# Graph attention with layer norm on one core: yT and V from seven block products in place of eight

## The chip, the core and the metric

One core of a Trainium2 chip runs the whole program. The metric is the device time of one execution in microseconds, lower is better; the time of a kernel is the median of its runs.

## The reference

For each of 128 batches, x is 128 nodes by 512 features, and adj is a 128 by 128 matrix of edges, about one in eight set.

```python
output = einsum('bni,io->bno', x, weight)
q = einsum('bni,io->bno', x, wq)
k = einsum('bni,io->bno', x, wk)
alpha = einsum('bno,bmo->bnm', q, k)
alpha = maximum(alpha, 0.0) * (adj != 0)
alpha = softmax(alpha, axis=1)
y = x + einsum('bnm,bmo->bno', alpha, output)
return (y - mean(y)) / sqrt(var(y) + 1e-5)      # over the last axis
```

All is float32.

## The kernel before, in words

Every matrix product is made three times in a reduced-precision float32 form (F32R, one pass each): an operand is split into a high part (a cast to F32R on ScalarE) and a low part (the whole minus the high part, on VectorE), and hi x hi, hi x lo and lo x hi are added up in PSUM. alpha is x M x^T with M = wq wk^T, made once at the start (L229 to L238). The host hands x over twice, once as it is (x) and once transposed in chunks of 128 features (xt).

The 128 batches go through in 32 groups of four. For a group, TensorE makes (L249 to L314):

1. yT = M^T x^T (L254 to L266): 4 output chunks x 4 chunks of the contraction x 3 terms, 48 matmuls of 512 columns (four batches side by side), each output chunk into a bank of its own;
2. the attention product of the group before (`attend`, L240): 12 matmuls of 512;
3. V = x W and alpha = x y of each batch together (`multiply`, L283), with the chunks of xT as weights: W and the batch's slice of y stand side by side, 640 columns, cut into two moving operands of 320 (`head`, `tail`): 4 batches x 4 chunks x 3 terms x 2 halves, 96 matmuls of 320.

The other engines follow in orders written out by hand, one program per engine with semaphores. ScalarE (L395) casts the high parts of xT, y and V, takes the exponential and normalises (`normalise`, L386: scale and bias by pointers). VectorE (L573) makes the low parts (`split`, L447), masks (L485), makes the softmax's max, shift, sum and quotient (L509 to L530), the residual and the layer norm's statistics (L538 to L571). GpSimd (L630) has only the root and the offset of the layer norm, two instructions of 128x4 per group. SP (L179) issues all steady loads and stores. The last group (L305) is cut finer so that its softmax and norm end early.

## Time and profile before

| | |
|---|---|
| median of 3 runs | 915.95 us (915.66 to 916.23) |
| span of the profiled execution | 913.9 us |
| around the span, median less span | 2.05 us |
| instructions | 13368 |
| TensorE busy, matmuls | 903.1 us (99%), 5056 |
| VectorE busy | 586.9 us (64%) |
| ScalarE busy | 354.3 us (39%) |
| GpSimd busy | 45.3 us (5%) |
| moved by DMA | 112.31 MB, 123 GB/s over the span |

The span runs from the first to the last instruction of the profiled execution; the time of a run has some 2 us more around it. PE is TensorE's matmul row, PEld its weight loads, DVE VectorE, ACT ScalarE, POOL GpSimd, SP the engine that issues DMAs. Matmuls are pipelined: one is shown from its start to its modelled end and so overlaps the next one; the distance of two starts is what each costs.

### The profile page before, as it was taken

Reading aid. Unit: us, or ns where it says so; the run is one execution under the profiler, and the core shown is the slowest. Engines: PE = TensorE matmul, PEld = TensorE weight load, DVE = VectorE, ACT = ScalarE, POOL = GpSimd, SP = SyncE. Lnnn points to the kernel's source line nnn. Section 1 sums busy time; section 2 is a strip of 40 time slices with the busy share of each in tenths; the row PEclk is TensorE's granted clock in tenths of the full one; section 3 lists DMA queues with packets and bytes.
Section 4 is the critical chain, followed back from the end, with each engine's and each line's share of the span. In section 5 each row is a group of like instructions: output and inputs, shape, how many; then the busy total and the mean of one; then the engine's idle time right before and its main releaser. Section 6 shows DMA issues by size and latency. Waiting matters only on the chain.

```text
span 913.9 us, 13368 instructions
## 1 busy us (share of the span) xinstructions
PE 903.1 (99%) x5056; PEld 821.5 (90%) x5056; DVE 586.9 (64%) x1258; ACT 354.3 (39%) x601; POOL 45.3 (5%) x74
## 2 busy tenths in 40 slices
PE   9999999999999999999999999999999999999995
PEld 6998899998899988899988999988999988999885
DVE  5567656677566676566676566675665765666757
ACT  6333343333443343443333433334433434433324
POOL 0000000000000000000000000000000000000001
PEclk9999999999999999999999999999999999999998
DMA  9123333223332223432233431234332344422122
GB/s 340 51 85 123 149 149 124 73 104 147 149 149 102 93 103 149 149 145 79 111 112 149 149 139 62 109 137 149 149 111 84 103 149 149 149 85 110 57 93 92
DMA packets 44344, 112.31 MB, mean 123 GB/s; under 512 B 2224, under 2 KB 2224, under 8 KB 40112
## 3 DMA queue, kind: packets, MB, share of 16 engines
q1 hardware_dynamic: 44048, 111.68, 32.8%
q10 hardware_dynamic: 288, 0.52, 0.1%
q8 instruction: 5, 0.08, 0.0%
q14 instruction: 3, 0.02, 0.0%
HBM read 78.64 MB, written 33.55 MB: 123 GB/s over the span
## 4 chain that ended last, share of the span: by engine, by line
PE 96%; DVE 2%; ACT 0%; DMA 0%; issue 0%; POOL 0%; POOLq 0%
PE pair L292 48%; PE pair L264 38%; PE pair L245 9%; PE pair L235 1%; DVE stats L546 1%; DVE x_in L541 1%; DMA wqt_raw<-in_wqt 0%; DVE v_lo L449 0%; ACT x_in L390 0%; DVE row_max L513 0%; DVE prob L529 0%; DVE shifted L518 0%; DVE masked L488 0%; DVE row_sum L525 0%; DVE mean_gap L559 0%
## 5 line engine op out<-in xcount | busy, mean ns | idle before, releaser
L449 DVE TENSOR_TENSOR v_lo<-pair,v_hi 128x512 fp32r<-128x512 f32 (+2 forms) x132 | 89.1, 675 | 209.1 <-ACT v_hi L374 207.4
L264 PE MATMUL pair<-xt_lo,m_hi 128*128 128x512 f32 x512 | 199.6, 390 | 0.0
L264 PE MATMUL pair<-xt_hi,m_hi 128*128 128x512 f32 x512 | 199.5, 390 | 0.0
L264 PE MATMUL pair<-xt_hi,m_lo 128*128 128x512 f32 x512 | 199.2, 389 | 0.0
L374 ACT CAST v_hi<-pair 128x512 fp32r<-128x512 f32 x124 | 72.1, 582 | 308.8 <-PE pair L292 308.8
L292 PE MATMUL pair<-wy_hi,xt_lo 128*128 128x320 f32 x512 | 158.2, 309 | 0.0
L292 PE MATMUL pair<-w_hi,xt_lo 128*128 128x320 f32 x512 | 158.2, 309 | 0.0
L292 PE MATMUL pair<-w_lo,xt_hi 128*128 128x320 f32 x512 | 158.2, 309 | 0.0
L292 PE MATMUL pair<-wy_lo,xt_hi 128*128 128x320 f32 x512 | 158.2, 309 | 0.0
L292 PE MATMUL pair<-wy_hi,xt_hi 128*128 128x320 f32 x512 | 158.2, 309 | 0.0
L292 PE MATMUL pair<-w_hi,xt_hi 128*128 128x320 f32 x512 | 158.1, 309 | 0.0
L449 DVE TENSOR_TENSOR wy_lo<-pair,wy_hi 128x512 fp32r<-128x512 f32 x128 | 88.4, 692 | 94.8 <-ACT wy_hi L368 94.8
L368 ACT CAST wy_hi<-pair 128x512 fp32r<-128x512 f32 x128 | 75.4, 589 | 173.3 <-PE pair L264 173.3
L390 ACT ACTIVATE x_in<-x_in,offset,rstd 128x512 f32<-128x512 f32 x128 | 97.4, 808 | 56.1 <-POOL offset L642 56.1
L264 PEld LDWEIGHTS pair<-xt_hi,m_lo 128*128 128x128 f32 x512 | 96.1, 188 | 20.2
L264 PEld LDWEIGHTS pair<-xt_hi,m_hi 128*128 128x128 f32 x512 | 96.1, 188 | 19.2
L264 PEld LDWEIGHTS pair<-xt_lo,m_hi 128*128 128x128 f32 x512 | 96.1, 188 | 18.8
L292 PEld LDWEIGHTS pair<-w_hi,xt_hi 128*128 128x128 f32 x512 | 96.1, 188 | 1.3
L292 PEld LDWEIGHTS pair<-wy_hi,xt_hi 128*128 128x128 f32 x512 | 96.1, 188 | 1.2
L292 PEld LDWEIGHTS pair<-w_lo,xt_hi 128*128 128x128 f32 x512 | 96.1, 188 | 0.1
L292 PEld LDWEIGHTS pair<-wy_lo,xt_hi 128*128 128x128 f32 x512 | 96.1, 188 | 0.0
L292 PEld LDWEIGHTS pair<-w_hi,xt_lo 128*128 128x128 f32 x512 | 96.1, 188 | 0.0
(58 smaller groups left out, 990.7 us busy)
## 6 DMA issues: line engine op xcount, KB each, us to landing
xt_in<-in_xt SPq DMA_DIRECT2D x32, 1024.0 KB, 6.8
x_in<-in_x SPq DMA_DIRECT2D x32, 1024.0 KB, 5.3
out_y<-x_in SPq DMA_DIRECT2D x31, 1024.0 KB, 4.3
adj_in<-in_adjt SPq DMA_DIRECT2D x32, 256.0 KB, 4.9
wqt_raw<-in_wqt SPq DMA_DIRECT2D x4, 256.0 KB, 5.5
w_raw<-in_w SPq DMA_DIRECT2D x1, 1024.0 KB, 10.6
wkt_raw<-in_wkt ACTq DMA_DIRECT2D x2, 256.0 KB, 4.1
wkt_raw<-in_wkt SPq DMA_DIRECT2D x2, 256.0 KB, 6.5
```

What stands on the lines that cost most here:

```text
L235: last = nc.tensor.matmul(bank[4 + i], q[:, o, c], k[:, o, :], start=o == n == 0, stop=o == chunks - 1 and n == len(terms) - 1)
L245: last = nc.tensor.matmul(attended(last_one, b), p[:, c], v[:, b, :], start=n == 0, stop=n == len(terms) - 1)
L264: last = nc.tensor.matmul(bank[j], m[:, i, c], t[:, i, :], start=i == n == 0, stop=i == chunks - 1 and n == len(terms) - 1)
L292: last = nc.tensor.matmul(to, t[:, i, b * P:(b + 1) * P], wy, start=i == n == 0, stop=i == chunks - 1 and n == 2)
L368: nc.scalar.copy(wy_hi[:, j, :, w_tail:half], bank[j].rearrange("p (b n) -> p b n", b=G)).then_inc(y_hi_done, 1)
L374: nc.scalar.copy(v_hi[:, b, :], v_of[b]).then_inc(v_hi_done, 1)
L390: last = nc.scalar.activation(result[s][:, b, :], x_in[s][:, b, :], ACT.Identity, bias=offset[:, b:b + 1], scale=rstd[:, b:b + 1])
L449: return nc.vector.tensor_tensor(lo, whole, hi.bitcast(F32), ALU.subtract)
L541: nc.vector.tensor_tensor(x_in[s][:, b, :], attended(last_one, b), x_in[s][:, b, :], ALU.add).then_inc(residual_done, 1)
L546: nc.vector.bn_stats(stats[:, b, :], x_in[s][:, b, :]).then_inc(stats_done, 1)
```

## The change

The work goes in pairs of batches (64 "halves" of a loop round of four pairs, q counts pairs). x of a pair is a two-by-two block matrix, rows by batch, columns by half of the features: A11, A12 (batch 0), A21, A22 (batch 1), each 128 nodes by 256 features. M and W are cut into two by two blocks of 256 by 256. Both yT and V are then made by Winograd's form of Strassen's scheme: sums S1 = A21 + A22, S2 = S1 - A11, S3 = A11 - A21 and S4 = A12 - S2 of x's blocks (GpSimd, `sums`), four such sums of M's and of W's blocks once at the start, seven products A11, S2, S1, S3, A12, A22, S4, and seven additions per result (VectorE, `y_u2_add` and its like, from PSUM and SBUF).

A product is 2 chunks x 3 terms (`product`). For y it has 256 columns, two pairs side by side, and is made once per half for each of two output chunks j; for V it has 256 columns, and in four of the seven products (A11, A12, A22, S1) the needed columns of y stand beside the block of W, 384 columns, which gives alpha as well: batch 0's is the sum of A11's and A12's parts, batch 1's of S1's and A22's.

TensorE's program alternates products of V of pair q with products of y of pair q + 2, so that what a product of one needs from the other engines is made beside a product of the other. y's blocks must pass through additions, a cast and a low part before V's products use them as moving operands, in two slots of one tile (wy_hi, wy_lo), one slot for each pair of a quad; the second slot may be written when the A22 product of the odd half has read it. GpSimd takes over the block sums, the low parts of S1 to S4, the difference y_d, most of y's low parts, and a 0/1 mask from adj (`keep`). The layer norm's statistics go from VectorE's bn_stats to accumulator outputs: the residual's sum on VectorE, a sum of squares on ScalarE (`square`). The softmax's sum is an accumulator output of the exponential. Before the loop, all of M's and W's blocks are combined and split, and ScalarE, GpSimd and SP wait for all of it; a first half(-1, 2) and half(-1, 3) make y alone. The host cuts xt into the four blocks.

The core of the diff follows (what goes is the kernel above from L170 on, except for the first product M). First the seven products and TensorE's half, in which u is q + 2:

```diff
+PRODUCTS = (A11, S2, S1, S3, A12, A22, S4)
...
+            def product(to, left, right, opens):
+                (l_hi, l_lo), (r_hi, r_lo) = left, right
+                for c in range(2):
+                    for n, (lt, rt) in enumerate([(l_hi, r_hi), (l_hi, r_lo), (l_lo, r_hi)]):
+                        last = nc.tensor.matmul(to, lt[:, c, :], rt[:, c, :], start=opens and c == n == 0,
...
+            def half(r, k):
+                if has_v:
...
+                    pe.wait_ge(y_c11_lo, q - slot + 2)
...
+                    v_product(A11, slot, s, v_a, opens=True)
+                if has_y:
...
+                    y_product(A11, j, s_next, y_a, opens=True)
...
+                    v_product(S2, slot, s, v_b, opens=True)
...
+                    y_product(S2, j, s_next, y_b, opens=True)
+                if has_v:
+                    if after_v:
+                        pe.wait_ge(v_c12, q)
+                    pe.wait_ge(y_lo_done, (q - slot) * 2 + 3)
+                    v_product(S1, slot, s, v_c, opens=True)
...
+                    pe.wait_ge(v_u2, q + 1)
+                    v_product(S3, slot, s, v_b)
...
+                    pe.wait_ge(y_lo_done, (q - slot) * 2 + 4)
+                    v_product(A12, slot, s, v_a)
...
+                if there(r, k - 1):
+                    attend(r, k - 1)
...
+                    v_product(A22, slot, s, v_b)
...
+                    y_product(A22, j, s_next, y_b)
...
+                    v_product(S4, slot, s, v_c)
...
+                    y_product(S4, j, s_next, y_c)
```

Two of ScalarE's casts of y:

```diff
+            def y_hi_second_slot(r, k):
+                u = r * 4 + k
+                if there(r, k - 1):
+                    act.wait_ge(v_done, (u - 1) * EACH + NTH[A22])
+                nc.scalar.copy(wy_hi[:, 0:4, 0, 3 * P:BANK], yt[0][:, 0:4, P:HALF]).then_inc(y_hi_done, 1)
+            def y_hi_d_c21(r, k):
+                u = r * 4 + k
+                act.wait_ge(y_d, u + 1)
+                for n in (2, 3):
+                    last = nc.scalar.copy(both_slots(wy_hi[:, n, 1, :]), each_pair(yt[1][:, n, :]))
+                last.then_inc(y_hi_done, 1)
```

GpSimd's half:

```diff
+            def half(r, k):
+                j = k % 2
+                if there(r, k):
+                    edges_here(r, k)
+                if there(r, k + 1):
+                    y_diff(r, k + 1)
+                if there(r, k):
+                    keep(r, k)
+                if j == 0 and there(r, k):
+                    y_lo_d_c21(r, k + 1)
+                    y_lo_c12(r, k + 1)
+                if j == 1 and there(r, k + 1):
+                    y_lo_first_slot(r, k + 1)
+                if there(r, k - 2):
+                    root(r, k - 2)
+                if there(r, k + 4):
+                    x_lo_part(r, k + 4, S1, S4, 2)
+                if there(r, k + 5):
+                    sums(r, k + 5)
+                if j == 1 and there(r, k + 1):
+                    y_lo_second_slot(r, k + 1)
+                if there(r, k + 4):
+                    x_lo_part(r, k + 4, S4, S4 + 1, 4)
```

The host's blocks:

```diff
+    halves = x.reshape(pairs, 2, nodes, 2, 2, P).transpose(0, 5, 1, 3, 4, 2)
+    quarters = np.stack([halves[:, :, 1, 0], halves[:, :, 0, 0], halves[:, :, 0, 1], halves[:, :, 1, 1]], axis=2)
```

ScalarE's half casts, in this order: y's low second chunk (even halves), the rest of V of the pair before, first copies of V and y, A11 of x four pairs ahead, the exponential, a copy of alpha, the high part of the probabilities, `square`, S1 to S3 of x, C11 of V and y, `normalise`, A12 and A22 of x, the second slot (odd halves), S4. VectorE's goes through the additions in the order in which TensorE's products end, with the low parts of x, V and C11 of y, the mask, the reciprocal, the low part of the probabilities and the residual between them.

## Rows read from the trace of the kernel before

**Rows 1.** The page: span, busy time and instructions by engine, granted clock in 40 slices.

```profile
span 913.9 us, 13368 instructions
...
PE 903.1 (99%) x5056; PEld 821.5 (90%) x5056; DVE 586.9 (64%) x1258; ACT 354.3 (39%) x601; POOL 45.3 (5%) x74
...
PEclk9999999999999999999999999999999999999998
```

**Rows 2.** The chain that ended last, in time: start us, us, what; one steady group.

```profile
18.02 10.88 PE pair L264 x48
...
84.30 14.07 PE pair L292 x96
98.37 10.90 PE pair L264 x48
109.28 2.72 PE pair L245 x12
```

**Rows 3.** Busy time by engine in one group: window, its length, PE, PEld, DVE, ACT, POOL.

```profile
98.37:126.07 27.70, 27.70 (x158) 25.34 (x157) 17.83 (x38) 10.64 (x18) 1.33 (x2) 1.00 0.33 123
```

**Rows 4.** Matmuls in order of time: start us, us, engine, line, operands.

```profile
111.61 0.39 PE L245 MATMUL pair<-v_hi,p_lo 128*128 128x512 f32 x1
111.83 0.30 PE L292 MATMUL pair<-w_hi,xt_hi 128*128 128x320 f32 x1
111.98 0.31 PE L292 MATMUL pair<-wy_hi,xt_hi 128*128 128x320 f32 x1
```

**Rows 5.** Weight loads in order of time, around a wait in the last group.

```profile
897.93 0.19 PEld L245 LDWEIGHTS pair<-v_hi,p_hi 128*128 128x128 f32 x1
898.04 0.19 PEld L245 LDWEIGHTS pair<-v_lo,p_hi 128*128 128x128 f32 x1
```

**Rows 6.** Groups of VectorE instructions by form: busy us, mean ns, idle before.

```profile
L449 DVE TENSOR_TENSOR xt_lo<-xt_in,xt_hi 128x512 fp32r<-128x512 f32 x128 | 82.1, 683 | 1.2 <-ACT xt_hi L340 1.2
...
L449 DVE TENSOR_TENSOR wy_lo<-w_raw,wy_hi 128x768 fp32r<-128x768 f32 x4 | 3.6, 952 | 0.0
...
L449 DVE TENSOR_TENSOR p_lo<-prob,p_hi 128x256 fp32r<-128x256 f32 x2 | 0.8, 422 | 0.1
```

**Rows 7.** VectorE and ScalarE in order of time: two instructions of 512 in a row.

```profile
98.89 1.14 ACT L340 CAST xt_hi<-xt_in 128x512 fp32r<-128x512 f32 x2
...
107.82 1.28 DVE L449 TENSOR_TENSOR xt_lo<-xt_in,xt_hi 128x512 fp32r<-128x512 f32 x2
```

**Rows 8.** Groups of ScalarE instructions by form.

```profile
L390 ACT ACTIVATE x_in<-x_in,offset,rstd 128x512 f32<-128x512 f32 x128 | 97.4, 808 | 56.1 <-POOL offset L642 56.1
...
L340 ACT CAST xt_hi<-xt_in 128x512 fp32r<-128x512 f32 x128 | 75.7, 618 | 1.3 <-DMA xt_in<-in_xt 1.3
...
L329 ACT ACTIVATE ignored<-minus_half 128x4 f32<-128x4 f32 x1 | 0.2, 205 | 0.0
```

**Rows 9.** Groups of GpSimd instructions by form.

```profile
L640 POOL TENSOR_TENSOR rstd<-var_eps,minus_half 128x2 f32<-128x2 f32 x1 | 0.7, 702 | 11.7 <-DVE var_eps L570 11.7
L633 POOL MEMSET zeros<- 128x512 bf16 x1 | 0.5, 525 | 0.0
...
L642 POOL TENSOR_TENSOR offset<-minus_mean,rstd 128x2 f32<-128x2 f32 x1 | 0.2, 192 | 0.1
```

**Rows 10.** A handover from VectorE to GpSimd, in order of time.

```profile
116.13 0.16 DVE L570 TENSOR_TENSOR var_eps<-square_term,gap_term 128x4 f32<-128x4 f32 x1
...
116.37 1.01 POOL L640 TENSOR_TENSOR rstd<-var_eps,minus_half 128x4 f32<-128x4 f32 x1 [26.22 <-DVE var_eps L570]
```

**Rows 11.** The start on ScalarE: M copied out of PSUM.

```profile
16.01 2.63 ACT L347 CAST m_hi<-pair 128x512 fp32r<-128x512 f32 x4 [1.43 <-PE pair L235]
```

**Rows 12.** The end: the last attention matmul and the last normalisation.

```profile
905.99 0.40 PE L245 MATMUL pair<-v_hi,p_lo 128*128 128x512 f32 x1
...
910.59 0.81 ACT L390 ACTIVATE x_in<-x_in,offset,rstd 128x512 f32<-128x512 f32 x1 [1.37 <-POOL offset L642]
```

**Rows 13.** DMA issues by size: the store of two batches, us to landing.

```profile
out_y<-x_in SPq DMA_DIRECT2D x1, 512.0 KB, 2.8
```

More of the change, by code:

```diff
@@ L219, in _ @@
+            for k in range(4):
+                half(rounds - 2, k)
+            for k in range(4):
+                half(rounds - 1, k)
+            half(rounds, 0)
+            half(rounds, 1)
+            for s in range(4):
+                sp.wait_ge(stored[s], rounds * 16)
         @block.tensor
         def _(pe):
+            def product(to, left, right, opens):
[3 more added lines that the diff above has]
+                        last = nc.tensor.matmul(to, lt[:, c, :], rt[:, c, :], start=opens and c == n == 0,
+                                                stop=c == 1 and n == 2, skip_group_check=not opens)
+                return last
@@ L316, in _ @@
-            group(0, 0, first=True)
-            with pe.Fori(0, groups // 2 - 1) as r:
-                group(r * 2 + 1, 1)
-                group(r * 2 + 2, 0)
-            group(last_group, 1, last_one=True)
+            half(-1, 2)
+            half(-1, 3)
+            for k in range(4):
+                half(0, k)
+            with pe.Fori(1, rounds - 2) as r:
+                for k in range(4):
+                    half(r, k)
+            for k in range(4):
+                half(rounds - 2, k)
@@ L424, in _ @@
-            group(0, 0, 1, first=True)
-            with act.Fori(0, groups // 2 - 1) as r:
-                group(r * 2 + 1, 1, r + 2)
-                group(r * 2 + 2, 0, r + 2)
-            group(last_group, 1, 0, last=True)
-            for b in range(3):
-                split_v_tail(last_group, b)
-            exponent(groups, *softmax_parts[0])
-            split_v_tail(last_group, 3)
-            normalise(last_group, 0, 0, 2, ends=False)
-            split_p(groups, *softmax_parts[0])
@@ L445, in _, with low, add @@
+            with act.Fori(1, rounds - 2) as r:
+                for k in range(4):
+                    half(r, k)
+            for k in range(4):
+                half(rounds - 2, k)
+            for k in range(4):
+                half(rounds - 1, k)
+            half(rounds, 0)
+            half(rounds, 1)
         @block.vector
         def _(dve):
-            def split(lo, whole, hi):
+            def low(lo, whole, hi):
                 return nc.vector.tensor_tensor(lo, whole, hi.bitcast(F32), ALU.subtract)
-            def split_xt(g, s, i):
-                dve.wait_ge(xt_hi_done, g * chunks + i + 1)
-                split(xt_lo[s][:, i, :], xt_in[s][:, i, :], xt_hi[s][:, i, :]).then_inc(xt_split, 1)
+            def add(to, one, other):
+                return nc.vector.tensor_tensor(to, one, other, ALU.add)
@@ new lines, in _ @@
+            pool.wait_ge(w_hi_done, 5)
+            low(wr_lo[:, 0:2, :, :], wt[:, 2:4, :, :], wr_hi[:, 0:2, :, :]).then_inc(w_split, 1)
+            pool.wait_ge(half_set, 1)
+            sums(0, 2)
+            half(-1, 2)
+            half(-1, 3)
+            for k in range(4):
+                half(0, k)
+            with pool.Fori(1, rounds - 2) as r:
+                for k in range(4):
+                    half(r, k)
+            for k in range(4):
+                half(rounds - 2, k)
+            for k in range(4):
+                half(rounds - 1, k)
@@ L650 @@
+            half(rounds, 0)
+            half(rounds, 1)
 def kernel(x, adj, L0_gnn_weight, L0_gnn_wq, L0_gnn_wk):
```

1089 lines of the change are left out of this document (673 added, 416 removed).

## The prediction

> **What bounds the kernel now.** I read the page's busy shares first, then the chain that ended last, then one steady group by engine, then single instructions. TensorE is busy 99% of the span and its granted clock is full, 2.4 GHz, in all but the last of 40 slices [rows 1]. The chain runs through TensorE alone: each group of four batches is 10.90 us of yT products (48 matmuls of 512 columns), 2.72 us of attention (12 of 512) and 14.07 us of V with alpha (96 of 320) [rows 2], 27.70 us in all, 32 times. In such a group VectorE works 17.83 us, ScalarE 10.64 and GpSimd 1.33 of 27.70 [rows 3]. So time falls if TensorE gets fewer columns, and only as long as three engines that now have room carry what the seven-product scheme adds.
>
> **TensorE, step by step.** 2.72/12 is 226.7 ns for 512 columns and 14.07/96 is 146.6 ns for 320 [rows 2]; single starts agree (0.22 and 0.15 us apart) [rows 4]. The difference is 0.417 ns per column, one column per cycle at 2.4 GHz, plus a fixed 13 ns. By that a 256-column matmul takes 120 ns and a 384-column one 173 ns. No row is shorter than 320 columns. Upper bound: 146.6 ns, should the weight load that stands before each matmul set a floor there. What speaks against it: where a load had to wait, the next load started 0.11 us later (897.93 and 898.04), when the first one's matmul went in [rows 5]; so a load needs about 0.11 us, just under 0.12. I take 120 ns.
>
> A half (two batches) then holds 42 yT matmuls of 256 columns (5.04 us), 24 V matmuls of 384 and 18 of 256 (4.16 + 2.16 us) and 6 attention matmuls of 512 (1.36 us): 12.72 us. Before, two batches took 13.85. The ideal gain is 1.13 us a half, 72 us over 64 halves; at 146.6 ns the half takes 14.3 us and the gain is a loss.
>
> **What the other engines get, per half.** VectorE's two sets of Winograd additions, splits, softmax and residual are 26 instructions with 6464 elements per partition. From 422, 683 and 952 ns for 256, 512 and 768 elements an element costs 1.04 ns [rows 6], and two in a row of 512 end after 1.28 us, so a further one costs some 65 ns beyond its elements [rows 7]: 6.7 + 1.7 us, and some 0.5 us for seven that wait for their predecessor: 8.9 us. ScalarE has 21 instructions with 7104 elements: 0.83 ns each and 0.1 us per instruction (two casts of 512 in 1.14 us [rows 7]), and about 0.1 us per pointer operand (808 against 618 ns with two pointers [rows 8]), 9.0 us. Its four accumulator outputs are in no row: nothing as the low end, one more small instruction of 205 ns each [rows 8] as the high end; 0.4 us taken. Both stay under 12.72, covered by TensorE, and cost nothing while they are on time.
>
> GpSimd is the open term. It gets the sums of blocks of x (four additions of 256), the low parts of S1 to S4 (768 and 256), the difference for y (256), the edge mask (256), the low parts of most of y (832 on average) and the two root operations: 3392 elements in 10.5 instructions, and the root. The trace shows no wide arithmetic there. Low end: the memset, 525 ns for 512 elements, 1.03 ns each with one stream [rows 9]. High end: three streams (two inputs, one output), each as dear, 3.1 ns. I take two streams, 2.05 ns, between the ends because an addition has two inputs where the memset has none. With 0.15 us fixed (192 ns for the two-element product) and 1.0 us for the root (702 + 192 ns and a handover) [rows 9] a half is 6.95 + 1.6 + 1.0 = 9.5 us; the ends are 6.1 and 13.1. The Trainium skill (GPSIMD Engine Reference, "Performance versus the Vector engine") gives 4497 ns for an addition of 2048 elements, 2.2 ns each; by it the half would be 10.1 us.
>
> **The handover that is late first.** The new program puts waits between nearly all products. Most have a product of the other stream between them and their producer. One has not: the S1 product of V in each even half waits for the low parts of y's second half. Its chain starts when the A22 product of V of the odd half before ends, since only then may the slot be overwritten: ScalarE copies 512 (0.62 us), GpSimd splits 512 (1.20), splits S4 of x (0.68), makes the y difference (0.68), ScalarE copies 2 x 256 (0.72), GpSimd splits 2 x 256 (1.35); five handovers of 0.08 us (116.29 to 116.37 [rows 10]) make it 5.65 us. TensorE covers it with A22, S4, A11 and S2 of y and S4, A11, S2 of V: 4 x 0.72 + 0.72 + 1.04 + 0.72 = 5.36 us. So 0.3 us are open in every pair of halves; at the low price the chain is 4.1 us and hidden, at the high one 7.2 us and the wait 1.9. What queues in front counts too: GpSimd's program is a fixed order, and it comes from the block sums, which wait for a load that SP issues only when the previous low parts are done, and VectorE's y addition stands behind its residual. One further instruction of 0.4 to 0.7 us ahead in either queue adds as much. I take 0.8 us per pair. Behind TensorE's wait stands all that follows on TensorE; the other engines gain slack from it.
>
> SP issues loads per two batches rather than four, of the same bytes in all, with the x load four buffers behind; TensorE's product waits keep it out of the way. I cost it at nothing; a 512 KB transfer lands in 2.8 us [rows 13], and the cover is most of a half.
>
> **Head and tail.** Until the yT products start, 18.0 us stay [rows 2]. Then M must be copied out (four copies in 2.6 us now [rows 11]), combined and split before the first product, and ScalarE, VectorE and GpSimd finish all of M's and W's parts before they serve the first products: on VectorE 14 instructions of 512 elements at 0.6 us from about 21 us on, on GpSimd two splits of 1024 elements (2.25 us each) after ScalarE's casts, to 32 us, and the third set of block sums. The first yT half so ends near 36 us, the second (7 more products with nothing of V between) near 42.5. Then 62 full halves; two more of V alone, 2 x (6.32 + 1.36) and some 1.5 us of waits: 17 us. Behind the last product: addition, cast, split, attention, residual, square, variance, root, normalise, store: 0.4 + 0.85 + 0.95 + 1.36 + 1.5 + 1.7 + 0.5 + 1.1 + 1.5 + 2.8, 12.7 us, against 7.9 us now from the last attention matmul at 905.99 to the end at 913.9 [rows 12].
>
> **Sum.** 42.5 + 62 x 12.72 + 17 + 12.7 = 860.8 us; 31 pairs x 0.8 = 24.8: a span of 885.6. The span of before is 913.9 [rows 1], its median run 915.95, so 2.05 us lie around it: 888 us, 28 less than the median. The own range of this case, with 0.3 to 1.5 us open per pair: 872 to 910.
>
> **Rivals.** Two ends of the same chain and two other bounds.
>
> Handover hidden (0.24): GpSimd near the memset's price. Then TensorE never waits: 863 us, 855 to 872 with the head's uncertainty. For it: GpSimd sits 95% idle now; against: one instruction more in front opens it.
>
> GpSimd and VectorE take turns (0.25), the case that ends slower. Each half VectorE runs six instructions with both inputs in SBUF (768 + 512 + 256 + 2 x 128 for splits, 128 for the mask), 2.9 us by [rows 6]. If these and GpSimd's cannot run together, GpSimd's half is 9.5 + 2.9 and about 1.5 us in which its ordered queue waits for ScalarE's casts: 13.9 us, and 62 x 13.9 plus the 74 us of head, tail and surroundings is 936. It decides from 13.6 us a half on, where the sum meets 916. For it: GpSimd's mid price leaves only 3.2 us of 12.72. Against: a smaller element price frees as much. No row shows the two together, since GpSimd has 45 us of work in the whole span [rows 1]. The Trainium skill (SBUF — State Buffer, "Who interferes with whom") says that a VectorE instruction with two SBUF inputs and a GpSimd instruction that reads SBUF share one port under an exclusive lock and the second to come waits for the whole of the first; by that rule this rival's mechanism holds, and the trace of before can neither confirm nor deny it.
>
> Short matmuls no cheaper (0.05): 60 of the 90 at 146.6 ns, a half of 14.3 us, 62 x 14.3 + 76 = 963. Against: the 0.11 us load [rows 5].
>
> No difference to be told (0.04): the losses in the handovers eat just the 1.13 us. That the change does not do what it says is no rival: the matmuls per two batches are 7 x 6 twice and 6, and the columns go from 30720 to 27648.
>
> **How the numbers follow.** The forecast has 0.42. A measurement of this kernel can tell 0.2%, 1.8 us, from no change. Faster: 0.42 + 0.24 = 0.66; slower 0.25 + 0.05 = 0.30; same 0.04. The range from 856 to 945 leaves out the short-matmul rival, the dearest part of the turn-taking and a sliver below.
>
> **What would show it.** Right: matmuls of 256 columns 0.12 us apart, TensorE's busy time down to some 820 to 850 us of its span, VectorE and ScalarE near 75%, GpSimd at 75 to 85%, and TensorE's longest total wait on a GpSimd split of y (the low parts), once per pair of halves, 0.3 to 1.5 us. Hidden: no such wait. Turn-taking: VectorE's two-input splits much longer than 1.04 ns per element plus 0.15 us, GpSimd over 95% busy and TensorE's waits on it in both halves. Wrong altogether: TensorE waiting on ScalarE or VectorE most, which would mean that I under-counted accumulator outputs or the waits between their own instructions.

## The result and the profile after

The changed kernel takes 1028.58 us (median of 4 runs, 1028.42 to 1029.99) against 916.0 for the kernel before in the same measurement: a ratio of 1.1234, 95% interval 1.1218 to 1.125. It is 112.6 us slower; 28 us faster was forecast, with a range that ended at 945. The profiled run has a span of 1026.9 us.

First the page of the changed kernel: busy times, the granted clock in 40 slices, and the chain that ended last by engine.

```profile
PE 886.8 (86%) x5824; PEld 856.1 (83%) x5824; DVE 698.1 (68%) x1818; ACT 632.1 (62%) x1626; POOL 732.8 (71%) x808
...
PEclk9689999999999999999999999999999999999997
...
PE 49%; POOL 27%; issue 11%; ACT 7%; DVE 1%; POOLq 1%; ACTq 0%
```

TensorE is busy 86% of the span and no longer 99% [rows 1]; the chain runs half through TensorE and 27% through GpSimd, where [rows 2] showed TensorE alone. The clock row shows nines, as before, but a nine is anything from 90% up: the mean granted clock of the run is 0.935, and 0.996 in the kernel before. So time is lost in two forms: TensorE waits, and it runs slower. The view of waits names the first form (what waited, for what, us in total, times, longest):

```profile
POOL rstd L907 <- DVE var_eps L740: 170.9, 64, 7.0
...
PE bank L220 <- POOL wy_lo L839: 107.6, 32, 6.2
```

TensorE has one wait that repeats: 32 times, 3.36 us each on average (the first, at the start, is 6.2; from the third to the thirtieth they are 3.3 and 3.4 by turns), on GpSimd's low part of y. It is the place that the prediction named, the S1 product of V in the even half. Everything else that TensorE waits for happens once.

One such wait, end to end, in the steady part. The lines are of the timeline (start, duration, engine, instruction, in brackets the idle time before it and what ended it), TensorE first, then ScalarE, VectorE and GpSimd:

```profile
504.46 0.33 PE L220 MATMUL bank<-wy_hi,xo_lo 128*128 128x384 f32 x1
...
513.52 0.44 PE L220 MATMUL bank<-wy_hi,xo_hi 128*128 128x384 f32 x1 [3.42 <-POOL wy_lo L839]
504.83 0.62 ACT L393 CAST xo_hi<-raw 128x512 fp32r<-128x512 f32 x1 [0.64 <-PE bank L220]
505.36 0.62 ACT L433 CAST wy_hi<-yt 128x512 fp32r<-128x512 f32 x1
505.86 0.42 DVE L605 TENSOR_TENSOR yt<-bank,yt 128x256 f32<-128x256 f32 x1
511.83 1.05 DVE L602 TENSOR_TENSOR v_lo<-vt,v_hi 128x768 fp32r<-128x768 f32 x1 [3.75 <-ACT v_hi L465]
501.56 0.72 POOL L907 TENSOR_TENSOR rstd<-var_eps,minus_half 128x2 f32<-128x2 f32 x1 [0.65 <-DVE var_eps L740]
...
506.61 1.08 POOL L851 TENSOR_TENSOR raw<-raw 128x256 f32<-128x256 f32 x1
507.66 1.28 POOL L839 TENSOR_TENSOR wy_lo<-yt,wy_hi 128x512 fp32r<-128x512 f32 x1
508.91 0.72 POOL L839 TENSOR_TENSOR xo_lo<-raw,xo_hi 128x256 fp32r<-128x256 f32 x1
509.60 0.72 POOL L864 TENSOR_TENSOR yt<-yt 128x256 f32<-128x256 f32 x1
510.29 1.07 POOL L899 TENSOR_SCALAR kept<-adj_in 128x256 f32<-128x256 int32 x1
511.35 0.72 POOL L839 TENSOR_TENSOR wy_lo<-yt,wy_hi 128x256 fp32r<-128x256 f32 x1
512.03 1.44 POOL L839 TENSOR_TENSOR wy_lo<-yt,wy_hi 128x256 fp32r<-128x256 f32 x1
```

The A22 product of the odd half ends where its last matmul of 384 columns is through, at about 504.64. ScalarE first takes a cast of x that waited for the same product (504.83), and begins the cast of y's second slot at 505.36. That ends at 505.98, but GpSimd, which has not been idle since 501.56, is in its block sums until 507.66. From there on GpSimd does six instructions in one piece, to 513.47, and S1 of V starts at 513.52, 8.9 us behind A22. TensorE's own work covers 5.5 of these (513.52 less the wait of 3.42 is 510.10).

The second form of loss, in windows of one us after the wait that ended at 482.98 (PE, PEld, DVE, ACT and POOL busy, then the granted clock, then DMA):

```profile
484.00:485.00 1.00, 1.00 (x8) 1.00 (x7) 0.00 (x0) 0.67 (x3) 0.00 (x0) 0.72 0.00 0
485.00:486.00 1.00, 1.00 (x6) 1.00 (x6) 0.62 (x2) 1.00 (x4) 0.00 (x0) 0.50 0.00 0
486.00:487.00 1.00, 1.00 (x6) 1.00 (x6) 0.33 (x1) 0.93 (x3) 0.00 (x0) 0.50 0.00 0
487.00:488.00 1.00, 1.00 (x7) 1.00 (x6) 0.64 (x4) 0.50 (x1) 0.21 (x1) 0.57 0.00 0
```

One to five us after TensorE resumes, the granted clock is 0.72, 0.50, 0.50 and 0.57: half speed is 1.2 GHz. From 488 to 489 it is back at 1.00. The mean granted clock is 0.94 to 0.96 in each of the 200 us stretches from 100 us on, so this goes on through the whole run. It does not follow every wait: behind 28 of the 32 the clock falls to half for some 3.4 us, and behind four not at all. The wait shown above, of 3.42 us up to 513.52, is one of these four:

```profile
516.00:517.00 1.00, 1.00 (x11) 1.00 (x10) 0.96 (x4) 1.00 (x4) 0.00 (x0) 1.00 0.00 0
```

Where the clock falls, it costs about 1.5 us (next section).

What was right is seen in the same trace: matmuls of 256 columns start 0.12 us apart.

```profile
492.68 0.28 PE L220 MATMUL bank<-wr_hi,xo_hi 128*128 128x256 f32 x1
492.80 0.28 PE L220 MATMUL bank<-wr_lo,xo_hi 128*128 128x256 f32 x1
```

### The profile page after: what moved, and what is told of

Its sections match the earlier page's. It is cut to its first block, busy times and chain, and to the rows that moved or that the text cites. A ratio compares the mean times of both kernels' runs of the same rounds, so it can differ in the third digit from the quotient of the medians.

```text
span 1026.9 us, 20061 instructions
## 1 busy us (share of the span) xinstructions
PE 886.8 (86%) x5824; PEld 856.1 (83%) x5824; DVE 698.1 (68%) x1818; ACT 632.1 (62%) x1626; POOL 732.8 (71%) x808
## 4 chain that ended last, share of the span: by engine, by line
PE 49%; POOL 27%; issue 11%; ACT 7%; DVE 1%; POOLq 1%; ACTq 0%
PE bank L220 45%; POOL wy_lo L839 11%; PE bank L341 5%; ACT squares L497 4%; POOL xo_lo L839 3%; POOL kept L899 3%; POOL raw L849 2%; POOL raw L846 2%; POOL yt L864 2%; POOL rstd L907 2%; ACT p_hi L490 1%; ACT wy_hi L426 1%; POOL raw L847 1%; DVE var_eps L740 1%; POOL raw L851 0%
## 5 line engine op out<-in xcount | busy, mean ns | idle before, releaser
L220 PE MATMUL bank<-xo_hi,m_hi 128*128 128x256 f32 x896 | 262.5, 293 | 17.5 <-DVE m_lo L602 9.5
L220 PE MATMUL bank<-wy_hi,xo_hi 128*128 128x384 f32 x512 | 180.9, 353 | 108.6 <-POOL wy_lo L839 107.6
L220 PE MATMUL bank<-xo_lo,m_hi 128*128 128x256 f32 x896 | 262.4, 293 | 0.0
L220 PE MATMUL bank<-xo_hi,m_lo 128*128 128x256 f32 x896 | 262.2, 293 | 0.0
L220 PEld LDWEIGHTS bank<-xo_hi,m_hi 128*128 128x128 f32 x896 | 180.0, 201 | 18.2 <-issue 18.1
L220 PEld LDWEIGHTS bank<-xo_hi,m_lo 128*128 128x128 f32 x896 | 179.8, 201 | 0.0
L220 PEld LDWEIGHTS bank<-xo_lo,m_hi 128*128 128x128 f32 x896 | 179.8, 201 | 0.0
L220 PE MATMUL bank<-wy_hi,xo_lo 128*128 128x384 f32 x512 | 179.1, 350 | 0.0
L839 POOL TENSOR_TENSOR xo_lo<-raw,xo_hi 128x768 fp32r<-128x768 f32 x124 | 171.2, 1381 | 9.6 <-ACT xo_hi L386 4.6
L220 PE MATMUL bank<-wy_lo,xo_hi 128*128 128x384 f32 x512 | 177.6, 347 | 0.0
L907 POOL TENSOR_TENSOR rstd<-var_eps,minus_half 128x2 f32<-128x2 f32 x64 | 46.0, 719 | 170.9 <-DVE var_eps L740 170.9
```

Of the source, the lines that this page charges most:

```text
L220: last = nc.tensor.matmul(to, lt[:, c, :], rt[:, c, :], start=opens and c == n == 0, stop=c == 1 and n == 2, skip_group_check=not opens)
L839: return nc.gpsimd.tensor_tensor(lo, whole, hi.bitcast(F32), ALU.subtract)
L907: nc.gpsimd.tensor_tensor(rstd[t][:, :], var_eps[t][:, :], minus_half[:, :], ALU.pow).then_inc(rstd_done, 1)
```

## The experiments

The runs stand against 915.9 to 916.1 for the kernel before on the same chip. Each version was run once, except the two that are given with an interval. A useful measure across them is the distance of two S1 products of V in even halves, one pair of halves: 30.53 us in most pairs of the changed kernel (482.98 to 513.52), and 28.98 where the clock did not fall (513.52 to 542.50).

**What does the clock cost?** 24 matmuls of 256 columns on a block of M, whose result nobody reads, are put ahead of the wait, so that TensorE is busy while it waits.

```diff
+                    if slot == 0 and there(r, k - 2):
+                        pe.wait_ge(residual_done, (q - 1) * 2)
+                        for _ in range(24):
+                            nc.tensor.matmul(attended[0][:, 0:HALF], m_hi[:, 0, 0, 0:P], m_hi[:, 0, 0, :], start=True, stop=True)
                     pe.wait_ge(y_lo_done, (q - slot) * 2 + 3)
```

> Edit: in each even half 24 extra matmuls of 256 columns (2.8 us, into an attention bank that is free then, their result is thrown away) stand before TensorE's wait for the low parts of y; nothing else moves. Theory R (a ring): the period of a pair of halves is TensorE's own way from the even S1 product to the end of the odd one, about 13.6 us plus what the half clock behind the wait costs (mean granted clock 0.9525 from 100 to 900 us, 1.4 us per pair), and then a chain of about 15 us over ScalarE and GpSimd back to the even S1 product. The extra work lies inside the wait of 3.4 us and keeps the clock up, so the 1.4 us go: about 985 us, mean clock above 0.98. Rival T (GpSimd and VectorE take turns, GpSimd's total work sets the period): TensorE would only wait longer, 1025 to 1030 us. A third: 2.8 us of work that is not covered by the wait would cost up to 90 us more.

Measured: 988.54 us, near theory R's 985, mean clock 0.982 against 0.935, and the wait is still there behind the 24 matmuls (0.48 and 0.58 us by turns in the steady part). A pair takes 29.04 us (466.18 to 495.22):

```profile
466.18 0.44 PE L220 MATMUL bank<-wy_hi,xo_hi 128*128 128x384 f32 x1 [0.48 <-POOL wy_lo L843]
...
491.61 3.03 PE L284 MATMUL bank<-m_hi 128*128 128x256 f32 x24
495.22 0.44 PE L220 MATMUL bank<-wy_hi,xo_hi 128*128 128x384 f32 x1 [0.58 <-POOL wy_lo L843]
```

So the half-speed stretch is 1.5 us of most pairs, 40 us in all: the chain and the order are the same, only TensorE is kept at work, and the granted clock is 1.00 from 100 to 850 us. That was no part of the prediction.

**Why does GpSimd come late?** The root of the layer norm stands in GpSimd's order ahead of the low parts of x and the block sums, and waits for VectorE's variance, which waits for ScalarE's squares. These stand behind the cast of y's first slot, the high part of the probabilities and a copy of alpha, and that copy waits for the odd half's S1 product. S1 of the even half waits for GpSimd in turn, so this closes a ring. Two edits loosen it: the first-slot cast goes ahead of the exponential, and the squares go to the end of the half before, with the variance earlier in VectorE's order. They were run alone and together; both together are called the ring cut below.

```diff
+                if j == 1 and there(r, k + 1):
+                    y_hi_first_slot(r, k + 1)
                 if there(r, k - 1):
                     exponent(r, k - 1)
```

> Edit: on ScalarE the cast of y's first slot (odd halves) stands before the exponential instead of behind the high part of the probabilities. R: the chain then leaves the cast, but GpSimd's root still waits for the variance, whose squares stand behind the same copy of alpha: 0.4 us per pair less, 1010 to 1020 us. T: no change, 1025 to 1030 us.

```diff
-                if there(r, k - 2):
-                    square(r, k - 2)
...
                     x_hi_s4(r, k + 4)
+                if there(r, k - 1):
+                    square(r, k - 1)
```

On VectorE the variance moves from behind `v_u3_c22` to behind `v_rest_low`. Then both edits together.

> Edit: ScalarE's squares go to the end of the half before, VectorE's variance to just behind the low part of the rest of V, so that GpSimd's root finds its variance. R: the root's wait leaves the chain (0.65 us in the odd half; the 4.2 us of the even half are not on the chain), 1003 to 1013 us. T: no change beyond 5 us.

> Edit: both orders of the two kernels before. R: now nothing in GpSimd's queue waits for the odd S1 product any more, GpSimd runs through and reaches the second slot before its cast is ready; what stays is the chain from the odd A22 product that the prediction laid out, about 7 us against 5.4 of cover: 0.7 to 1.6 us of wait per pair, too short for the clock to fall. 870 to 900 us, far more than the sum of the two single edits. T: GpSimd's work stays the same, so at most the 20 to 30 us of the two single edits.

Measured: the cast alone 1027.39 us, the squares alone 998.18, both 976.43. The first is no gain, where theory R had 1010 to 1020 and T (GpSimd's sum of work) its 1025 to 1030: GpSimd only waits longer for the variance, 238.4 us in all in place of 170.9. The second gives 30 us, more than R's 15 to 25, where T had none. Together they give 52, more than the two apart and more than T's 20 to 30, but the wait stays (view of waits, both edits):

```profile
PE bank L220 <- POOL wy_lo L839: 79.5, 32, 6.3
```

GpSimd's low part of the second slot in that version, and what VectorE does then (timeline):

```profile
509.33 1.82 POOL L839 TENSOR_TENSOR wy_lo<-yt,wy_hi 128x512 fp32r<-128x512 f32 x1 [0.44 <-ACT wy_hi L433]
509.31 0.68 DVE L602 TENSOR_TENSOR xo_lo<-raw,xo_hi 128x512 fp32r<-128x512 f32 x1
```

The expectation of 870 to 900 fell. GpSimd is now idle (0.44 us) when ScalarE's cast arrives, so its queue is out of the way; yet 2.35 us a pair are left (in the steady part; the 79.5 us hold one of 6.3 at the start). What is left is the chain behind A22, which the prediction had summed to 5.65 us. One link of it has become longer: the second-slot low part takes 1.82 us here and 1.28 in the changed kernel (1758 and 1306 ns in the mean of all 32), and in the pair shown it starts 0.02 us after a VectorE subtraction with both inputs in SBUF.

**Is it GpSimd's amount of work?** Two edits take work from it at different places. In the first, VectorE makes the mask, behind its addition c12.

```diff
-                if there(r, k):
-                    keep(r, k)
...
+            def edges(r, k):
...
+                nc.vector.tensor_scalar(kept[s][:, :, :], adj_in[s][:, :, :], 0.0, 0.0, ALU.is_equal, ALU.is_equal
+                                        ).then_inc(kept_done, 1)
```

> The mask (kept = adj not zero) is made by VectorE behind the sum c12 of yT instead of by GpSimd between y_diff and the low parts of blocks d and c21. Theory R (what counts is the chain in front of the even half's S1 product of V, not how much GpSimd has to do): in the trace of the changed kernel the mask stands in that chain only for as long as it outlasts ScalarE's cast of the same two blocks, which runs beside it; 0.35 us a pair comes free, 31 pairs, 11 us: 1010 to 1022. Rival T (GpSimd has more work than fits, at 11.45 us a half, and the time follows its sum): the mask's 1.07 to 1.45 us leave every half, 62 halves, 66 to 90 us: 940 to 962.

In the second, VectorE makes the low parts of d and c21, the last two links of the chain (c21 is a block of y, d the difference of two, both operands of V's products), with a semaphore of their own (the lines that go are GpSimd's, those that come VectorE's).

```diff
-                    y_lo_d_c21(r, k + 1)
                     y_lo_c12(r, k + 1)
...
+                if k % 2 == 0 and there(r, k):
+                    y_lo_d_c21(r, k + 1)
                 if there(r, k - 1):
                     v_rest_low(r, k - 1)
```

> The two low parts of yT blocks d and c21 in their second place (for the even half's S1 product of V) are made by VectorE at the head of the even half, with a semaphore of their own, instead of by GpSimd behind the mask. Theory R: two GpSimd subtractions of 1.0 to 1.1 us each leave the chain and two VectorE subtractions of about 0.42 us each come in, and the mask no longer stands in it; 1.3 to 2 us of the 3.36 us wait a pair go, 31 pairs, 40 to 62 us, and with the shorter wait some of the lost clock: 950 to 988. Rival T (GpSimd's sum of work, 2.1 us a pair less): 965 too, so this run alone doesn't tell the two apart; together with the run of the mask it does, since R gives this one four times as much as that one, T less than that one. Rival U (the cast of those blocks or the waiting VectorE is late instead): 1015 to 1030.

Measured: 980.05 and 939.76 us. The mask took 88.8 us off GpSimd's busy time (732.8 to 644.0) and 48.5 off the total; the low parts took 58.0 off it (to 674.8) and 88.8 off the total. Time does not follow GpSimd's sum: the second edit gave 1.8 times as much as the first with two thirds of the work, and theory T, which has it the other way round, falls. Theory R, with its factor of four, has the direction, not the sizes: the mask gave 48.5 where it allowed 7 to 19, the low parts 88.8 where it allowed 41 to 79. For the mask the view of waits has 27.5 us less of waiting, 0.86 a pair; the clock, which falls 14 times in place of 28, is the other 21 us at 1.5 each:

```profile
PE bank L220 <- POOL wy_lo L849: 80.1, 32, 6.1
```

The timeline tells where it comes from, VectorE's low part of V and GpSimd's second of the two low parts of y:

```profile
490.34 1.53 DVE L602 TENSOR_TENSOR v_lo<-vt,v_hi 128x768 fp32r<-128x768 f32 x1 [2.80 <-ACT v_hi L465]
490.33 0.72 POOL L849 TENSOR_TENSOR wy_lo<-yt,wy_hi 128x256 fp32r<-128x256 f32 x1
```

In the changed kernel VectorE's 768-element low part of V starts at 511.83, ahead of GpSimd's second low part (512.03), and that one takes 1.44 us in place of 0.72. Without the mask GpSimd is there first (490.33 against 490.34): it takes 0.72, and it is VectorE that takes 1.53 in place of 1.05. GpSimd's second low part takes 1.44 us in 31 of the 32 pairs of the changed kernel, and 0.72 in all 32 of this version. So most of the 0.86 us, 0.72 in this pair, is who came first to what the two engines share, and the rest is the mask.

The run of the low parts shows the clock from the other side. One wait of each run in the timeline, the low parts first, the mask second:

```profile
499.37 0.44 PE L220 MATMUL bank<-wy_hi,xo_hi 128*128 128x384 f32 x1 [1.69 <-DVE wy_lo L605]
```
```profile
491.11 0.44 PE L220 MATMUL bank<-wy_hi,xo_hi 128*128 128x384 f32 x1 [2.54 <-POOL wy_lo L849]
```

And a window of one us some three us behind each, in the same order:

```profile
502.00:503.00 1.00, 1.00 (x10) 1.00 (x9) 0.77 (x3) 1.00 (x4) 0.00 (x0) 1.00 0.00 0
```
```profile
493.00:494.00 1.00, 1.00 (x7) 1.00 (x6) 0.29 (x2) 1.00 (x3) 0.00 (x0) 0.50 0.00 0
```

Behind this wait of 1.69 us the clock stays at 1.00 in every window to 505; behind that of 2.54 us it is 0.50. One pair of each does not make a rule, though. In the run of the low parts two of 28 waits of that length are followed by half clock all the same, this one among them:

```profile
581.60 0.44 PE L220 MATMUL bank<-wy_hi,xo_hi 128*128 128x384 f32 x1 [1.81 <-DVE wy_lo L605]
```
```profile
584.00:585.00 1.00, 1.00 (x6) 1.00 (x6) 0.61 (x2) 1.00 (x5) 0.00 (x0) 0.50 0.00 0
```

Counted over the steady waits of each run, the share that a fall follows grows with the wait:

| run | wait at S1 of V, us | waits | followed by half clock |
|---|---|---|---|
| the changed kernel | 3.3 to 3.45 | 28 | 25 |
| squares early | 2.75 to 2.9 | 28 | 17 |
| mask on VectorE | 2.4 to 2.55 | 28 | 13 |
| ring cut | 2.3 to 2.45 | 31 | 12 |
| low parts on VectorE | 1.7 to 1.8 | 28 | 2 |
| ring cut and low parts on VectorE (below) | 0.65 to 0.9 | 31 | 0 |

That is why 22 us less of waiting (80.1 to 58.0 in total) gave 40 us between the runs of the mask and of the low parts: with the one at the start, the clock falls 14 times in the first and 3 times in the second, at 1.5 us each.

**The shared way by itself.** The changed kernel with a stretch at its end in which only GpSimd and VectorE work: GpSimd subtracts 256 elements four times, alone, then together with four VectorE instructions of one kind. GpSimd's side of it:

```diff
+            for n in range(2, 7):
+                for i in range(4):
+                    last = nc.gpsimd.tensor_tensor(out_g[i], raw[1][:, 0, :], raw[1][:, 1, :], ALU.subtract)
```

> The changed kernel with a stretch added at its end in which nothing else runs: four GpSimd subtractions of 256 elements alone, four VectorE subtractions of 512 elements with both inputs in SBUF alone, and then four GpSimd subtractions of 256 started together with four VectorE instructions of one kind at a time: 512 elements with both inputs in SBUF, 256 the same, 512 with one input in PSUM and one in SBUF, scaling of 256 elements from SBUF, scaling of two elements. If the two engines hold each other up only when VectorE has both inputs in SBUF: alone 0.72 and 0.65 us; in the first two of these stretches one or the other takes 0.2 to 1.0 us longer, and their sum is near the sum of the two alone; in the three others the GpSimd instructions take 0.72 us and VectorE's their own time. If any SBUF input does it, the third and fourth are longer too; the last one tells whether the 0.17 us scaling of two elements, 0.5 us in the changed kernel's trace, is held up by GpSimd. The time is that of the changed kernel plus some 20 us.

The time was 1049.49 us, the changed kernel and 21 us. A line with x4 or x2 stands for so many instructions in a row; GpSimd's lines first, then VectorE's; the last line is of the view by source line, with the shortest, middle and longest time of two instructions in ns:

```profile
1023.56 2.78 POOL L1006 TENSOR_TENSOR raw<-raw 128x256 f32<-128x256 f32 x4
...
1029.16 4.11 POOL L1015 TENSOR_TENSOR raw<-raw 128x256 f32<-128x256 f32 x4
...
1038.00 2.78 POOL L1015 TENSOR_TENSOR raw<-raw 128x256 f32<-128x256 f32 x4
1026.37 1.29 DVE L845 TENSOR_TENSOR raw<-raw 128x512 f32<-128x512 f32 x2 [3.81 <-POOL raw L1006]
...
1029.24 2.32 DVE L849 TENSOR_TENSOR raw<-raw 128x512 f32<-128x512 f32 x2 [0.38 <-POOL raw L1012]
1031.48 2.33 DVE L849 TENSOR_TENSOR vt<-raw 128x512 f32<-128x512 f32 x2
...
1038.08 1.29 DVE L857 TENSOR_TENSOR raw<-bank,raw 128x512 f32<-128x512 f32 x2 [0.37 <-POOL raw L1020]
...
1041.09 1.52 DVE L861 TENSOR_SCALAR raw<-raw 128x256 f32<-128x256 f32 x2 [0.52 <-POOL raw L1020]
```
```profile
L865 DVE TENSOR_SCALAR raw<-x_sum x2: 155/410/666, 1044.4 to 1045.0; 128x2 f32<-128x2 f32 x2
```

Alone, four GpSimd subtractions take 2.78 us and four of VectorE's with 512 elements 2.50 (two lines of 1.29, 26.37 to 28.87). Together, both inputs in SBUF: 4.11 and 4.57 us, 4.65 from the first start to the last end, where one after the other would be 5.28. With VectorE's 256 elements from SBUF, the stretch between these, GpSimd's four take 3.31. With one input in PSUM (the line with bank) nothing changes: 2.78 and 2.5. Scaling of 256 elements takes 0.76 us each, but was not run alone. Scaling of two elements from SBUF is held up too: the first of the two in the last line takes 0.67 us, the other 0.155, and 0.17 is the shortest of this form in the changed kernel's profile. So both alternatives of the expectation fell: scaling has one SBUF input and is held up, and the addition with one SBUF input beside one in PSUM is not. The Trainium skill (SBUF — State Buffer, "Who interferes with whom") says that a VectorE instruction with two SBUF inputs and a GpSimd instruction that reads SBUF share one port under an exclusive lock and that the later one waits for the whole of the earlier one; for this pair the run agrees that they hold each other up, and is a little milder, 4.65 us where whole waits would give 5.28.

**Shortening the chain.** The first of three runs is the ring cut and the low parts on VectorE, with no other edit.

> The ring cut (first-slot cast ahead of the exponent, squares and variances half a turn earlier) and the low parts of d and c21 on VectorE, together. What was left with the ring cut is a wait of 2.4 us a pair at the same product, at the end of a chain of 7.1 to 7.8 us behind the odd half's A22. Theory R: the low parts take 0.9 in place of 2.1 us and the mask's 1.05 falls out, so that the chain is 5.2 to 6.0 us against a cover of 5.4: the wait falls under 0.7 us a pair, 31 times 1.7 to 2.4 us, 53 to 74 us off 976, and most of the clock comes back: 885 to 925. Rival T: 976 less 65: 911 as well, but with the wait at the same place and GpSimd without idle time. Rival U (VectorE, at 11 us a half, is now late with x or V): 940 to 980, and the wait named at a product is on VectorE's low parts of x or V.

Measured 912.75 us, inside 885 to 925, and the first version that is level with the kernel before (915.9, a difference of 0.35% in one run); the wait is 0.75 us a pair in the steady part (30.4 in all, 5.5 of it at the start). The next one also makes the difference on VectorE right behind c21, lets S1 wait for the first slot and d, c21 alone, and puts the mask behind y's low parts:

```diff
                     y_c21_add(r, k + 2)
+                    y_diff(r, k + 2)
...
-                    pe.wait_ge(y_lo_done, (q - slot) * 2 + 3)
+                    pe.wait_ge(y_lo_done, (r * 2 + k // 2) * 3 + 1)
+                    pe.wait_ge(y_lo_v, r * 2 + k // 2 + 1)
...
+                if there(r, k):
+                    keep(r, k)
                 if there(r, k - 2):
                     root(r, k - 2)
```

> As the run before, and also: block d of yT (the difference) is made by VectorE right behind c21, the even half's S1 product waits only for the first-slot and d, c21 low parts (the second-slot low parts are waited for by the products that read them), and the mask is made behind the low parts of yT. The chain behind the odd half's A22 is then c21 0.45, difference 0.45, cast 0.8, two low parts 0.85 and handovers of some 0.1 us each: 3 us against a cover of 5.4. Theory R: no wait at that product, clock at or near 1.0, and a half at TensorE's 12.7 us: 865 to 890, below the kernel before. Rival U (VectorE, some 12 us a half with what it has taken over, becomes late): 900 to 950.

Measured: 893.18 us, 3 above R's 865 to 890 and below U's 900 to 950; the ratio to the kernel before is 0.975, interval 0.9734 to 0.9766. What each of its three moves gave was not tried. The page of this version, the wait that is left, and VectorE's two low parts ahead of it:

```profile
PE 845.4 (95%) x5824; PEld 814.2 (91%) x5824; DVE 776.1 (87%) x1946; ACT 634.8 (71%) x1626; POOL 619.4 (69%) x680
```
```profile
PE bank L220 <- DVE wy_lo L605: 12.7, 32, 0.5
```
```profile
495.87 0.75 DVE L605 TENSOR_TENSOR wy_lo<-yt,wy_hi 128x256 fp32r<-128x256 f32 x2
```

TensorE is 95% busy, its wait is 0.39 us a pair, and a pair takes 26.09 us (52.17 for two). VectorE is now at 87%. The low parts begin 1.0 us after ScalarE's cast ended (494.87), behind a row maximum and an addition. A last edit moved them ahead of these two.

```diff
                 if there(r, k - 1):
                     v_c12_add(r, k - 1)
+                if k % 2 == 0 and there(r, k):
+                    y_lo_d_c21(r, k + 1)
+                if there(r, k - 1):
                     row_max(r, k - 1)
```

> The run with the chain on VectorE, with one step moved: VectorE makes the low parts of d and c21 behind its first addition of the half instead of behind the row maximum and the next addition of yT, 0.67 us earlier. In that run they begin 1.0 us after ScalarE's cast of the same blocks has ended, and the S1 product of V waits 0.39 us for them in every pair. Theory R: the wait goes, 31 times 0.39, 12 us: 879 to 884, against 893.2. If the two instructions that now come later (row maximum, c12) are waited for instead: 890 to 895.

Measured: 893.63 us, ratio 0.9757, interval 0.9743 to 0.977: no gain. The wait on the low parts is gone (0.3 us in all), but another of 0.44 us a pair stands in its place a little later, at S3 of V, for VectorE's addition u2; neither of the two instructions that the expectation named, but one behind them:

```profile
PE bank L220 <- DVE vt L608: 14.2, 32, 1.1
```

VectorE's order is the limit there now; what it does first, the other waits for. Just ahead of that addition stands the variance, a scaling of two elements, and beside a low part on GpSimd it takes 0.70 us:

```profile
496.99 0.94 POOL L859 TENSOR_TENSOR wy_lo<-yt,wy_hi 128x256 fp32r<-128x256 f32 x1 [2.73 <-ACT wy_hi L449]
497.26 0.70 DVE L756 TENSOR_SCALAR var_eps<-square_sum 128x2 f32<-128x2 f32 x1
```

In every other half, where GpSimd is idle then, it takes 0.16. The difference is more than the wait of 0.44; whether the wait goes with it was not tried. Last, the version of 893.18 us without the ring cut (the three edits of that pair of runs taken back), to see whether GpSimd's late turn still matters when S1 reads nothing of GpSimd's that stands behind its root:

> The run with the chain on VectorE, without its ring cut (exponent ahead of the first-slot cast, squares and variances two halves late, as in the changed kernel). Theory R (GpSimd's fixed order, started by the odd half's S1 product of V and held up by the root, feeds the same wait as long as the second low part of yT stands in it): the even half's S1 product no longer reads anything that GpSimd makes behind its root, so the ring cut is worth little now: 893 to 905. Rival W (the ring counts by itself, through the low parts of S1 to S4 of x or the root, whatever the chain of yT does): 925 to 945, by the 27 us that the ring cut was worth between the two runs with the low parts of d and c21 on VectorE (939.8 and 912.8).

Measured 907.94 us, 3 above R's range and 17 below W's: little, but not for R's reason alone. The wait is 0.9 and 1.15 us by turns in place of 0.39, and the same two VectorE instructions as above take 2.09 us in place of 0.75, since GpSimd's turn now falls on the same time:

```profile
503.42 2.09 DVE L605 TENSOR_TENSOR wy_lo<-yt,wy_hi 128x256 fp32r<-128x256 f32 x2
503.07 1.30 POOL L858 TENSOR_TENSOR wy_lo<-yt,wy_hi 128x512 fp32r<-128x512 f32 x1
504.32 0.91 POOL L858 TENSOR_TENSOR xo_lo<-raw,xo_hi 128x256 fp32r<-128x256 f32 x1
```

GpSimd holds VectorE up without any semaphore between them.

## Why the prediction was wrong

The sum against the profiled run (1028.67 us, 140.7 above the forecast):

| term | forecast, us | measured, us | difference over the run |
|---|---|---|---|
| TensorE's own work, a pair | 25.44 | 25.70 (26.09 less 0.39 in the version of 893 us) | 31 x 0.26 = 8 |
| wait at S1 of V, in all | 24.8 (31 x 0.8) | 107.6 (32 waits, 3.36 in the mean) | 83 |
| clock behind the wait, where it falls | 0 | 1.47 (30.53 less 25.70 and 3.36) | 28 x 1.47 = 41 |
| first product of V starts | 42.5 | 51.2 | 9 |
| last product of V to the end | 12.7 | 15.5 | 3 |

These make 144. The two halves of V alone, outside the 31 pairs, came 1 us cheaper than the 17 forecast: 19.8 us from the last product of y to the last of V, less a wait of 2.3 and a fall of the clock that the table has already. That leaves the terms some 2 us too high.

- **Right: the price of the matmuls.** 120 ns for 256 columns against 0.12 us between starts; with the waits removed a pair is 25.70 us against the 25.44 of the sum. TensorE's busy time, forecast at 820 to 850 us, is 845 in the version of 893 us; in the changed kernel it is 887, with part of the matmuls at half clock. The rival of short matmuls that are no cheaper is out. So the block products themselves give what was worked out: the version of 893 us does the same arithmetic and beats the kernel before by 2.5%.
- **Right: the place.** The wait named first is the one that came, once per pair, on GpSimd's low part of y, with a cover of 5.5 us against 5.36.
- **Wrong, the largest term: "One further instruction of 0.4 to 0.7 us ahead in either queue adds as much. I take 0.8 us per pair."** The chain behind A22 was 8.9 us and not 5.65. The difference, link by link in the rows above: ScalarE begins 0.7 us late because a cast of x is ahead (505.36 against 504.64); GpSimd begins the second-slot low part 1.7 us after that cast has ended (507.66 against 505.98; a handover of 0.08 was in the sum), because its order puts root, low parts and four block sums first; the mask outlasts the cast beside it by 0.15 (1.03 us from the difference to the low parts, where the sum had 0.88); the two last low parts take 2.1 in place of 1.35, 0.72 of it because VectorE came first. The prediction saw that "what queues in front counts too", and allowed for one instruction; it did not follow what the queue itself waits for. GpSimd's order is tied to TensorE by the root: it may not go on before the variance, which hangs on the odd half's S1 product, so that its late start is built into every pair. The runs show this in two steps (waits of the steady part): with the ring cut the queue is gone and the wait falls from 3.36 to 2.35 a pair; with the last low parts on another engine it falls to 1.75; with both to 0.75.
- **Missing: what a wait does to TensorE's clock.** The prediction priced a wait by its length. Behind 25 of 28 waits of 3.3 to 3.45 us TensorE ran some 3.4 us at half clock, behind 13 of 28 of 2.4 to 2.55 us, and behind none of 31 under 0.9 us. The run with dummy matmuls gave back 40 us with the chain as it was, so this is shown and no mere reading of windows.
- **The rival of turn-taking (936 us, chance 0.25)** had the mechanism right and its place wrong. GpSimd and VectorE do hold each other up; the run that measured it alone shows it. But the prediction let it count as throughput, deciding from 13.6 us of GpSimd a half; GpSimd worked 11.45 us a half (732.8 in 64) at 71%, and TensorE waited for it in even halves alone. It counted as latency in one link, 0.72 us a pair. Nor was GpSimd's amount of work the cause by another way: 89 us less of it gave 48 us, 58 us less at the end of the chain gave 89.
- **GpSimd's price** was nearly right for additions and for the strided low parts (256 elements take 0.72 us at the least, against 0.68) and wrong for the mask (1.07 us at the least and 1.45 in the mean, against 0.68). That the strided low parts take 0.96 in the mean is the hold-up by VectorE: one of the three in each pair takes 1.44.
- **The head**: the first products wait longer for M's and W's parts, 9.5 us for m_lo and 8.0 for y's first addition, and the clock is 0.66 between 20 and 50 us. It is 9 of the 141.

What stays open: how much of the loss in the changed kernel is the port in all links together. Only the last link (0.72 us, in 31 of 32 pairs) and the second-slot low part (0.53, in 28 of 32 pairs of the ring-cut version) were read; a version that keeps the order and takes VectorE's instructions out of GpSimd's way was not tried.

Also open: how much of the chain is needed at all. By the kernel's indices (`v_product`), the even half's S1 reads of y the first slot and block c21. The second slot, the difference, the mask and the low part of d stand ahead of it because of GpSimd's order and of one count that serves all of them; neither the prediction nor the versions above make use of this, except that the version of 893 us lets S1 start without the second slot. In the rows above c21 is complete at 506.28 (VectorE's addition at 505.86). A cast of 0.40 us and a low part of 0.72 right behind it would end near 507.5, an estimate from these rows, ahead of the 510.10 at which TensorE's own work is done. This was not tried.

## What to carry to other kernels

A hidden handover must be costed from the instruction that frees it through every queue that it passes, with what each queue's head is itself waiting for: here 5.65 us by durations became 8.9 us by queues, and the order on GpSimd, off the critical path by its busy time, decided. Put the links of a chain that has just enough cover on the engine that makes the link before, ahead of work that nobody waits for; a few moves of this kind turned 12% slower into 2.5% faster with the same arithmetic. And price a repeated wait on TensorE by its length and by the clock behind it: here 1.5 us more, behind nearly every wait of 3.3 us, behind fewer than half of those of 2.4, and behind none under 0.9.

## What was not expected of the hardware

- The granted clock fell to half for some 3.4 us *after* TensorE had resumed, up to 1.6 us later, and not behind every wait of the same length: behind 25 of 28 waits of 3.3 to 3.45 us, 13 of 28 of 2.4 to 2.55, two of 28 of 1.7 to 1.8.
- A VectorE instruction of two elements can be held up by GpSimd: the scaling that gives the mean takes 0.52 us in the mean in the changed kernel (0.17 at the least). The scaling that gives the variance, of the same size, comes while GpSimd is idle there and takes 0.16.
- GpSimd's comparison of 256 int32 elements with a constant takes at least 1.07 us, longer than an addition of two float32 operands of that size (0.72).
- Each accumulator output is a second instruction: 0.19 us on ScalarE, near the high end that the prediction set from [rows 8], and 0.08 on VectorE.
